# Value products of four heads in one slot instead of two, and five steps set into other slots

## The chip, the cores and the metric

One core of one Trainium2 chip. The metric is the device time of one execution in microseconds (us). The times shown are the median of three runs and their span. A profiled execution is one more run, taken by the hardware profiler; its trace is what the rows further down come from.

## What is computed

For 16 batches of a [128 tokens, 256 channels] input x, the reference does two residual steps:

```
x = x + tanh(g_xattn) * cross_attention(layernorm(x), ctx, mask, mask, Wq, bq, Wk, bk, Wv, bv)
x = x + tanh(g_ffn)   * causal_attention(layernorm(x), W_gate, W_qkv)
```

Cross attention takes x[b] as 128 channels by 256 positions. q, k and v are 128x128 projections of it and of the context, with 16 heads of 8 channels. dot = q k / sqrt(8) is masked with the product of two position masks (masked places get -1e6), softmax runs over 256 keys, and the values are summed with it. The causal part has 16 query heads of 16 channels and a single k and v for each token, chosen among 16 heads by the largest gate; softmax over 128 tokens with the causal mask.

## The kernel before, in words

The work is written out by hand for each engine: PE (matmuls), ACT (ScalarE), DVE (VectorE), POOL (GpSimd) and SP (the queue that issues the DMAs). Each engine runs its own list in order and waits on semaphores. `schedule` (L255) runs `cross_step(s)` for s = -4 to 17 and then `causal_step(s)`; the first causal steps are called from inside cross steps 14 to 17 (`joins`, L267).

A cross step has 16 slots, h = 0 to 15, one for each head, and several batches are in it at a time:

- Batch s+4 **enters**, while there is one (s = -4 to 11): DVE normalises x (`normalise`, slot 3), PE projects q and k (`project_qk`, L588, slot 5), ACT copies them out with their bias (`qk_raw`, slots 5 and 6), POOL multiplies with the mask (L511), ACT rounds to bf16 (the high level, slots 9 and 10), POOL takes the rest (L517), ACT rounds that (the middle level, slots 12 and 13), POOL takes the low level (L525). PE projects v (`project_v`, L598, slot 8), DVE adds its bias (slot 9) and POOL lays the values out (`place_values`, L467). SP writes the levels to DRAM and loads them back as `stacks`, in which every head's three levels stand on 54 rows.
- Batch s+1 has its **maxima** taken: in slot h PE multiplies the stacks of head h (`max_scores`, L611, two matmuls) into one of three PSUM banks, and DVE reduces it to a negative maximum for each row (L1091). PE may write a bank again when the reduction three slots earlier has read it (`max_free`, L605).
- Batch s has its 16 maxima split in two levels and transposed (`turn_max`, L619, slot 3); SP loads them into two more rows of the stacks.
- Batches s-1 and s have their **exponentials** taken, 11 slots behind (`LAG`): in slot h PE multiplies the stacks with the maxima's rows (`exp_scores`, L637, two matmuls) into one of two PSUM banks, and ACT takes exp of it into `probs` (L906). PE may write a bank again when the exponential two slots earlier is done (`exp_free`, L630). The matmuls of `max_scores` and `exp_scores` stand in opposite halves of PE's rows and run side by side.
- The **value product** (`value_product`, L645) sums values with these probabilities for a quad, that is, four heads, in fp32. Each of its 8 calls of mm is two instructions on PE. A call with t does half of the keys of a quad: four heads, eight instructions, into four groups of 32 PSUM partitions. It stands where the head's number in its quad, j, is 1 (t = 0) or 3 (t = 1), so in the slots 0, 2, 4, ... 14. All four quads of a batch gather in one bank, `BANK_PV`, which ACT copies to `pv_out` in slot 15, ahead of that slot's exponential.
- Batch s-2 is **finished**: PE turns pv_out (`turn_outputs`, L662, slot 0), DVE makes reciprocals (slot 2) and `attn_t` (L1061, slot 4, two products), PE turns it back (`turn_back`, L675, slot 6) and DVE adds it to x (L1136, slot 8).

In steps 4 to 7 PE also transposes one part each of the feed-forward weights (`turn_ffn_weights`, L682, slot 10), and ACT copies it out (`copy_ffn_weights`, L878, slot 12). The transposes use the same bank as `turn_outputs`, which waits in the next step for the copies (L731). DVE takes the moments of x of batch s+6 in slots 10 to 12.

The order within a slot on PE is: the four score matmuls, the value product, `turn_max`, the feed-forward transposes, the projections, `turn_outputs`, `turn_back`. On ACT: `pv_out` (slot 15), the exponential, the copy of the maxima (slot 3), the feed-forward copies, the copies of the entering batch. On DVE: the reduction, the moments, then the normalisation or v's sum, then the work on batch s-2.

Of the kernel before, what the change touches and what calls it, by code (L numbers as in the profile page):

```python
# [101 lines left out]
def flamingo_kernel(nc, x, ctx_in, mask, g_xattn, g_ffn, Wq, bq, Wk, bk, Wv, bv, W_gate, W_qkv, out):  # L102
# [4 lines left out]
    PT = C // P  # L107
# [15 lines left out]
    with ExitStack() as stack:  # L123
# [157 lines left out]
        def ffn_weights_due(s):  # L281

            return s.c - FFN_WEIGHTS if 0 <= s.c - FFN_WEIGHTS < 4 else None
# [284 lines left out]
        def _(pe):  # L568
# [129 lines left out]
            def cross_step(s):  # L698
                out_b, nxt = s + -2, s + 1
                if s.c == -1:  # L700
                    pe.wait_ge(S["maskcol_ready"], 1)
                for h in range(H):
                    b, e = lagged(s, h, LAG, H)
                    quad, j = divmod(e, GROUPS)
                    if live(nxt):
                        max_free(nxt, h)
                    if live(b):
                        exp_free(b, e)
                    for t in range(PT):
                        if live(nxt):  # L710
                            max_scores(nxt, h, t)
                        if live(b):
                            exp_scores(b, e, t)
                    if j % 2:
                        b, q = (b + -1, GROUPS - 1) if quad == 0 else (b, quad - 1)
                        if live(b):
                            value_product(b, q, j // 2)
                    if h == 3 and live(s):
                        turn_max(s)
                    if h == 10 and ffn_weights_due(s) is not None:  # L720
                        turn_ffn_weights(s, ffn_weights_due(s))
                    for new in entering(s):
                        if h == 5:
                            project_qk(new, s if live(s) else None)
                        if h == 8:
                            project_v(new)
                    if h == 7 and s.c == -4:
                        turn_mask()
                    if h == 0 and live(out_b):
                        if ffn_weights_due(s + -1) is not None:  # L730
                            pe.wait_ge(S["wf_copied"], PT + ffn_weights_due(s + -1))  # L731
                        turn_outputs(out_b)
                    if h == 6 and live(out_b):
                        turn_back(out_b)
                    if joins(s, h, JOIN_HEAD):
                        causal_step(Batch(s.c - JOIN))
# [113 lines left out]
        def _(act):  # L850
# [15 lines left out]
            def cross_step(s):  # L866
                before = s + -1

                def copy_max(b):
                    act.wait_ge(S["maxT_mm"], b.times(1, 1))  # L870

                    if b.c >= 1:
                        last = b + -1
                        act.wait_ge(max_in[last.slot()], last.uses(2 * DMA, 2 * DMA))
                    copy(max_rows[:, :], psum[0:MAX_LEVELS * H * PT, BANK_C, 0:P // 2].bitcast(BF16))\
                        .then_inc(S["maxT_copied"], 1)

                def copy_ffn_weights(part):  # L878
                    act.wait_ge(S["wf_transposed"], part + 1)
                    if part == 0:  # L880
                        for c in range(PT):

                            copy(wfT[:, c, 0:C].rearrange("p (d h) -> p h d", h=H),
                                 psum[:, BANK_D, c * C:(c + 1) * C].rearrange("p (h d) -> p h d", h=H),
                                 scale=FFN_SCALE).then_inc(S["wf_copied"], 1)
                    elif part < 3:
                        copy(wfT[:, :, part * C:(part + 1) * C],
                             psum[:, BANK_D, :].rearrange("p (c o) -> p c o", c=PT)).then_inc(S["wf_copied"], 1)
                    else:
                        copy(wgT[:, :, :], psum[:, BANK_D, 0:PT * H].rearrange("p (c h) -> p c h", c=PT))\  # L890
                            .then_inc(S["wf_copied"], 1)

                for h in range(H):
                    b, e = lagged(s, h, LAG, H)
                    quad, j = divmod(e, GROUPS)
                    if h == 15 and live(before):


                        act.wait_ge(S["pv_done"], before.times(4, 4))
                        copy(pv_out[:, :], psum[:, BANK_PV, :]).then_inc(S["pv_copied"], 1)  # L900
                    if live(b):
                        act.wait_ge(S["scores_exp"], b.times(H, e + 1))
                        if j == 0:

                            reached(act, S["pv_done"], b, 4, quad - 1)
                        nc.scalar.activation(probs[:, quad % 2, j, :], psum[:, bank_exp[e % 2], :], ACT.Exp)\  # L906
                            .then_inc(S["exp_done"], 1)
                    if h == 3 and live(s):
                        copy_max(s)
                    if h == 12 and ffn_weights_due(s) is not None:  # L910
                        copy_ffn_weights(ffn_weights_due(s))
                    for new in entering(s):
                        n = h - 5
                        if n in (0, 1):
                            if n == 0:
                                act.wait_ge(S["qk_mm"], new.times(1, 1))
                                if new.c == 0:
                                    act.wait_ge(S["bias_copied"], 2)
                            copy(qk_raw[:, n, :], psum[:, BANK_C, n * C:(n + 1) * C], bias=bias_col[:, n:n + 1],
                                 function=ACT.Identity).then_inc(S["qk_copied"], 1)  # L920
                        n = h - 9
                        if n in (0, 1):
                            if n == 0:
                                if new.c >= 2:
                                    last = new + -2
                                    act.wait_ge(levels_out[last.slot()], last.uses(LEVEL_DMAS * DMA, LEVEL_DMAS * DMA))
                                act.wait_ge(S["qk_masked"], new.times(1, 1))
                            copy(qk_levels[:, new.slot(), n, 0, :], qk_f[:, n, :]).then_inc(S["qk_high"], 1)
                        n = h - 12
                        if n in (0, 1):  # L930
                            if n == 0:
                                act.wait_ge(S["qk_resid"], new.times(1, 1))
                            copy(qk_levels[:, new.slot(), n, 1, :], qk_rest[:, n, :]).then_inc(S["qk_mid"], 1)
                    if h == 7 and s.c == -3:
                        act.wait_ge(S["qk_low"], 1)
                        write_k_levels(act, Batch(0))
                    if h == 7 and s.c == -4:
                        act.wait_ge(S["maskT_mm"], 1)
                        copy(mask_col[:, :], psum[:, bank_max[0], 0:B * PT]).then_inc(S["maskcol_ready"], 1)
                    if h == 15 and s.c == -3:  # L940
                        act.wait_ge(S["gates_in"], 2 * DMA)
                        nc.scalar.activation(gates[:, :], gates_in[:, :], ACT.Tanh).then_inc(S["tanh_done"], 1)
                    if joins(s, h, JOIN_HEAD):
                        causal_step(Batch(s.c - JOIN))
# [52 lines left out]
        def _(dve):  # L997
# [68 lines left out]
            def cross_step(s):  # L1066
# [21 lines left out]
                for h in range(H):  # L1088
# [5 lines left out]
                            .then_inc(S["max_taken"], 1)  # L1094
                    if joins(s, h, 12):
                        causal_step(Batch(s.c - JOIN))
                    if h in (10, 11, 12) and s.c > -4:
                        for b in moments_due(s):
                            stat = moments_part(h - 10, b, stat)
                    for new in entering(s):  # L1100
                        if h == 3:
                            dve.wait_ge(S["rstd_ready"], new.times(1, 1))
                            reached(dve, S["qk_mm"], new, 1)
                            normalise(new, xn, meanvar[:, new.slot(RING), :], rstd[:, new.slot(RING), :], S["xn_ready"])
                        if h == 9:
                            if new.c == 0:
                                dve.wait_ge(S["bv_in"], DMA)
                            dve.wait_ge(S["v_mm"], new.times(1, 1))
# [20 lines left out]
                    if h == 2 and live(out_b):  # L1129
                        norm = normalise_outputs(0, out_b)  # L1130
                        norm = normalise_outputs(1, out_b, norm)
                    if h == 4 and live(out_b):
                        normalise_outputs(2, out_b, norm)
                    if h == 8 and live(out_b):
                        dve.wait_ge(S["attnT_mm"], out_b.times(1, 1))
                        v.tensor_tensor(xs[:, out_b.index, :], psum[:, BANK_D, 0:C], xs[:, out_b.index, :], ALU.add)\  # L1136
                            .then_inc(S["x_updated"], 1)
# [158 lines left out]
```

## Time and profile before

| what | us |
|---|---|
| median of three runs | 435.19 |
| span of the three runs | 432.75 to 437.32 |
| profiled execution | 432.48 |
| its span, first to last instruction | 430.7 |

Mean granted TensorE clock of the profiled execution: 0.981 of full speed.

The span is the part that a trace shows; the 1.8 us around it belong to the execution's own time. The cross steps with their exponentials run from about 57 to 285 us, and the causal steps behind them to the end. In a trace row the first number is the start in us, the second the length; an entry x8 holds eight instructions, with the length from the first start to the last end. What stands in brackets is the time for which the engine had been idle, and what ended that.

### The profile page before, as it was taken

The page shows a single profiled execution, that of the slowest core. Times are in us where ns is not written, and L with a number is a line of the kernel's source. Part 1 is how long each engine was busy: PE and PEld are TensorE (multiplying, and loading weights), DVE is VectorE, ACT ScalarE, POOL GpSimd, SP SyncE. Part 2 cuts the span into 40 slices and gives each one's busy share as a digit, 9 for nine tenths or more (in the row PEclk, how much of TensorE's full clock was granted, in tenths as well). Part 3 has the DMA queues.
Part 4 walks back from the last instruction along what each step waited for, and adds up shares of the span by engine and source line. Part 5 has one row for each costly group of instructions (what it writes and reads, how often), then busy time and mean ns, then how long its engine had stood idle before and what let it go on. Part 6 is the DMA issues. An engine that isn't in the chain of part 4 may idle for free.

```text
span 430.7 us, 9255 instructions
## 1 busy us (share of the span) xinstructions
PE 366.8 (85%) x3206; PEld 171.6 (40%) x3206; DVE 342.2 (79%) x881; ACT 265.1 (62%) x620; POOL 167.3 (39%) x298
## 2 busy tenths in 40 slices
PE   3538669988898989988999969897999999999954
PEld 2313323433343434333433333444445545645521
DVE  5568757898889898898899962356999999999961
ACT  2322157788878887788788756653656555656542
POOL 1785313234323432344120001103566666556533
PEclk9999999999999999999999978999999999999995
DMA  4497796968645746566355002102233323423220
GB/s 125 124 186 177 130 201 168 192 136 170 167 119 127 173 119 172 121 152 145 104 111 120 4 2 48 40 24 57 57 85 100 91 70 98 106 70 99 70 62 24
DMA packets 61173, 46.82 MB, mean 109 GB/s; under 512 B 19174, under 2 KB 56504, under 8 KB 61128
## 3 DMA queue, kind: packets, MB, share of 16 engines
q1 hardware_dynamic: 59876, 45.65, 45.6%
q8 instruction: 26, 0.43, 0.5%
q10 hardware_dynamic: 1252, 0.59, 0.5%
q14 instruction: 19, 0.16, 0.1%
HBM read 27.84 MB, written 17.92 MB: 106 GB/s over the span
## 4 chain that ended last, share of the span: by engine, by line
PE 51%; ACT 13%; DVE 10%; issue 9%; DMA 6%; POOL 6%; SPq 4%; ACTq 0%; POOLq 0%; DVEq 0%
PE psum L654 8%; PE psum L750 7%; ACT probs L906 7%; PE psum L613 6%; PE psum L782 4%; DVE neg_max L1091 4%; PE psum L762 3%; DMA pairs<-qk_levels 3%; PE psum L786 3%; PE psum L639 3%; POOL qk_f L511 3%; PE psum L808 3%; POOL qk_rest L517 2%; PE psum L671 2%; PE psum L801 2%
## 5 line engine op out<-in xcount | busy, mean ns | idle before, releaser
L1091 DVE TENSOR_REDUCE neg_max<-psum 128x2 f32<-128x512 f32 x256 | 166.9, 682 | 29.7 <-PE psum L613 28.1
L906 ACT ACTIVATE probs<-psum 128x512 f32<-128x512 f32 x256 | 144.3, 597 | 40.3 <-PE psum L639 38.1
L613 PE MATMUL psum<-stacks 54*128 54x256 bf16 x512 | 95.0, 290 | 25.8 <-ACT probs L906 10.1
L639 PE MATMUL psum<-stacks 56*128 56x256 bf16 x512 | 92.4, 279 | 0.7
L654 PE MATMUL psum<-probs,v_cols 128*32 128x256 f32 x1024 | 82.9, 396 | 1.6 <-ACT pv_out L852 0.6
L613 PEld LDWEIGHTS psum<-stacks 54*128 54x128 bf16 x512 | 33.6, 96 | 90.1 <-issue 44.9
L511 POOL TENSOR_TENSOR qk_f<-qk_raw,mask_all 128x512 f32<-128x512 f32 x16 | 20.3, 1272 | 87.4 <-ACT qk_raw L852 87.4
L1192 DVE TENSOR_REDUCE neg_max_f<-psum 128x4 f32<-128x512 f32 x64 | 43.5, 686 | 8.8 <-PE psum L786 8.8
L542 POOL TENSOR_SCALAR_AFFINE_SELECT probs_f<-probs_f 128x512 f32<-128x512 f32 x64 | 40.7, 649 | 20.0 <-ACT probs_f L961 17.1
L961 ACT ACTIVATE probs_f<-psum 128x512 f32<-128x512 f32 x64 | 36.2, 595 | 3.9 <-PE psum L801 3.5
L639 PEld LDWEIGHTS psum<-stacks 56*128 56x128 bf16 x512 | 31.4, 95 | 9.1 <-ACT probs L906 5.3
L750 PE MATMUL psum<-wfT,xnT 128*128 128x512 f32 x64 | 32.4, 629 | 0.2 <-DVE kv_sel L1252 0.2
L654 PEld LDWEIGHTS psum<-probs,v_cols 128*32 128x32 f32 x1024 | 20.8, 108 | 29.5 <-issue 28.5
L465 POOL TENSOR_TENSOR rstd_f<-rstd_f,half_power 128x1 f32<-128x1 f32 x16 | 8.8, 550 | 58.0 <-DVE rstd_f L1040 58.0
L517 POOL TENSOR_TENSOR qk_rest<-qk_f,qk_levels 128x512 f32<-128x512 f32 x16 | 18.8, 1174 | 30.7 <-ACT qk_levels L852 30.7
L852 ACT ACTIVATE qk_raw<-psum,bias_col 128x256 f32<-128x256 f32 x32 | 14.6, 473 | 20.3 <-PE psum L595 20.3
L782 PE MATMUL psum<-causal_bf,ident_bf 128*128 128x512 bf16 x64 | 24.7, 387 | 2.6 <-DVE neg_max_f L1192 0.5
L801 PE MATMUL psum<-qf_stack,kf_stack 98*128 98x512 bf16 x64 | 24.2, 381 | 2.5 <-DMA qf_stack<-maxf_rows 1.4
L786 PE MATMUL psum<-kf_stack,qf_stack 96*128 96x128 bf16 x256 | 24.9, 219 | 0.0
L786 PEld LDWEIGHTS psum<-kf_stack,qf_stack 96*128 96x128 bf16 x256 | 19.8, 98 | 9.5
L525 POOL TENSOR_TENSOR qk_levels<-qk_rest,qk_levels 128x512 bf16<-128x512 f32 x16 | 18.5, 1154 | 11.5 <-ACT qk_levels L852 11.4
L553 POOL TENSOR_TENSOR qf_rest<-qf_f,qf_lev 128x256 f32<-128x256 f32 x16 | 10.7, 671 | 29.3 <-ACT qf_lev L852 29.3
(127 smaller groups left out, 565.6 us busy)
## 6 DMA issues: line engine op xcount, KB each, us to landing
stacks<-pairs SPq DMA_DIRECT2D x32, 384.0 KB
pairs<-qk_levels SPq DMA_DIRECT2D x31, 192.0 KB, 2.2
pairs<-qk_levels SPq DMA_DIRECT2D x31, 128.0 KB, 2.1
qf_levels<-qf_lev SPq DMA_DIRECT2D x32, 96.0 KB, 1.9
qf_stack<-qf_levels SPq DMA_DIRECT2D x16, 192.0 KB, 2.9
xs<-in_x SPq DMA_DIRECT2D x16, 128.0 KB, 4.2
ctx<-in_ctx SPq DMA_DIRECT2D x16, 128.0 KB, 2.2
mask_all<-in_mask_Bx1x_fk SPq DMA_DIRECT2D x16, 128.0 KB, 4.0
```

What stands on the lines that cost most here:

```text
L511: nc.gpsimd.tensor_tensor(qk_f[:, :, :], qk_raw[:, :, :], mask_all[:, new.slot(RING), :].unsqueeze(1).to_broadcast([P, 2, C]), ALU.mult).t ...
L542: nc.gpsimd.affine_select(out=part, in_=part, compare_op=ALU.is_ge, fill=0.0, base=0, pattern=[[0, GROUPS], [1, T]], channel_multiplier=-1)\
L613: last = mm(psum[:, bank_max[b.times(H, h) % len(bank_max)], t * C:(t + 1) * C], stacks[first:first + MAX_X, b.slot(RING), 0, h // 2, t * ...
L639: last = mm(psum[:, bank_exp[h % 2], t * C:(t + 1) * C], stacks[first:first + ROWS_X, b.slot(RING), 1, h // 2, t * P:(t + 1) * P], stacks[ ...
L654: last = mm(psum[j * 32:(j + 1) * 32, BANK_PV, region * C:(region + 1) * C], v_cols[:, b.slot(V_RING), t, GROUPS * quad + j, :], probs[:, ...
L750: last = mm(psum[:, BANK_A, :], xnT[:, c, :], wfT[:, c, C:3 * C], start=(c == 0), stop=(c == PT - 1))
L782: mm(psum[:, bank, :].rearrange("p (h t) -> p h t", h=GROUPS), ident_bf[:, :], causal_bf[:, :].unsqueeze(1).to_broadcast([P, GROUPS, T]), ...
L786: last = mm(psum[:, bank, j * T:(j + 1) * T], qf_stack[0:MAX_ROW, b.slot(RING), GROUPS * n + j, :], kf_stack[0:MAX_ROW, b.slot(RING), :], ...
L906: nc.scalar.activation(probs[:, quad % 2, j, :], psum[:, bank_exp[e % 2], :], ACT.Exp)\
L961: nc.scalar.activation(probs_f[:, s.slot(), n * BANK:(n + 1) * BANK], psum[:, bank_exp[n % 2], :], ACT.Exp).then_inc(S["f_exp_done"], 1)
L1091: v.tensor_reduce(out=neg_max[:, nxt.slot(), h % 2, h // 2 * PT:(h // 2 + 1) * PT], in_=psum[:, bank_max[nxt.times(H, h) % len(bank_max)], ...
L1192: v.tensor_reduce(out=neg_max_f[:, n * GROUPS:(n + 1) * GROUPS], in_=psum[:, bank_max_f[n % 2], :] .rearrange("p (h t) -> p h t", h=GROUPS ...
```

## The change

On PE the value product moves from j = 1 and 3 (eight instructions each) to j = 2 (both t, sixteen instructions), that is to the slots 1, 5, 9 and 13. The feed-forward transposes move from slot 10 to 14, the projection of q and k from 5 to 7, that of v from 8 to 11, turning back from 6 to 4. On ACT the feed-forward copies move from slot 12 to 15, the raw copies from 5 and 6 to 7 and 8, the high level from 9 and 10 to 10 and 11, the middle level from 12 and 13 to 13 and 14. On DVE the moments move from slots 10 to 12 to slots 9 to 11, v's sum from 9 to 13, attn_t from 4 to 3, and the addition to x from 8 to 6. POOL and SP keep their lists.

```
PE, cross_step
-                    if j % 2:
+                    if j == 2:
                         b, q = (b + -1, GROUPS - 1) if quad == 0 else (b, quad - 1)
                         if live(b):
-                            value_product(b, q, j // 2)
+                            for t in range(PT):
+                                value_product(b, q, t)
-                    if h == 10 and ffn_weights_due(s) is not None:
+                    if h == 14 and ffn_weights_due(s) is not None:
                         turn_ffn_weights(s, ffn_weights_due(s))
                     for new in entering(s):
-                        if h == 5:
+                        if h == 7:
                             project_qk(new, s if live(s) else None)
-                        if h == 8:
+                        if h == 11:
                             project_v(new)
-                    if h == 6 and live(out_b):
+                    if h == 4 and live(out_b):
                         turn_back(out_b)
ACT, cross_step
-                    if h == 12 and ffn_weights_due(s) is not None:
+                    if h == 15 and ffn_weights_due(s) is not None:
                         copy_ffn_weights(ffn_weights_due(s))
-                        n = h - 5
+                        n = h - 7
...
-                        n = h - 9
+                        n = h - 10
...
-                        n = h - 12
+                        n = h - 13
DVE, cross_step
-                    if h in (10, 11, 12) and s.c > -4:
+                    if h in (9, 10, 11) and s.c > -4:
                         for b in moments_due(s):
-                            stat = moments_part(h - 10, b, stat)
+                            stat = moments_part(h - 9, b, stat)
-                        if h == 9:
+                        if h == 13:
...
-                    if h == 4 and live(out_b):
+                    if h == 3 and live(out_b):
                         normalise_outputs(2, out_b, norm)
-                    if h == 8 and live(out_b):
+                    if h == 6 and live(out_b):
                         dve.wait_ge(S["attnT_mm"], out_b.times(1, 1))
```

## Rows read from the trace of the kernel before

**Rows 1.** Windows of steps 9, 12: length, busy PE, PEld, DVE, ACT, POOL, clock, DMA

```profile
176.61:190.78 14.17, 12.82 (x147) 5.45 (x144) 12.75 (x29) 11.15 (x25) 5.10 (x9) 1.00 0.59 143
219.11:230.61 11.50, 11.04 (x140) 4.17 (x136) 10.82 (x22) 9.30 (x19) 0.00 (x0) 1.00 0.33 83
```

**Rows 2.** Waits from 62 to 218 us: us in total, times, longest

```profile
ACT probs L906 <- PE psum L639: 22.8, 44, 1.0
DVE neg_max L1091 <- PE psum L613: 16.8, 31, 0.7
PE psum L613 <- ACT probs L906: 9.5, 28, 0.4
```

**Rows 3.** Timeline of PE, around step 9

```profile
175.56 0.27 PE L613 MATMUL psum<-stacks 54*128 54x256 bf16 x1 [0.40 <-ACT probs L906]
...
176.04 0.64 PE L654 MATMUL psum<-probs,v_cols 128*32 128x256 f32 x8
176.61 0.66 PE L671 MATMUL psum<-ident,pv_out 128*128 128x128 f32 x4
177.20 0.28 PE L613 MATMUL psum<-stacks 54*128 54x256 bf16 x1
...
177.44 0.27 PE L613 MATMUL psum<-stacks 54*128 54x256 bf16 x1
...
177.75 0.64 PE L654 MATMUL psum<-probs,v_cols 128*32 128x256 f32 x8
...
180.39 0.70 PE L594 MATMUL psum<-xn,wT 128*128 128x256 f32 x2 [0.20 <-DVE xn L1043]
...
182.34 0.44 PE L679 MATMUL psum<-ident,attn_t 128*128 128x128 f32 x2
182.71 0.28 PE L613 MATMUL psum<-stacks 54*128 54x256 bf16 x1
...
188.93 0.27 PE L613 MATMUL psum<-stacks 54*128 54x256 bf16 x1 [0.23 <-ACT probs L906]
```

**Rows 4.** Timeline of ACT, the same stretch

```profile
174.82 0.59 ACT L906 ACTIVATE probs<-psum 128x512 f32<-128x512 f32 x1
175.30 0.60 ACT L852 ACTIVATE pv_out<-psum 128x512 f32<-128x512 f32 x1
...
177.66 1.78 ACT L906 ACTIVATE probs<-psum 128x512 f32<-128x512 f32 x3 [0.79 <-PE psum L639]
...
182.40 0.48 ACT L852 ACTIVATE qk_raw<-psum,bias_col 128x256 f32<-128x256 f32 x1
...
185.42 0.41 ACT L852 ACTIVATE qk_levels<-qk_f 128x256 bf16<-128x256 f32 x1
...
187.89 0.42 ACT L852 ACTIVATE qk_levels<-qk_rest 128x256 bf16<-128x256 f32 x1 [0.29 <-POOL qk_rest L517]
```

**Rows 5.** Timeline of DVE, the same stretch

```profile
177.63 1.29 DVE L1091 TENSOR_REDUCE neg_max<-psum 128x2 f32<-128x512 f32 x2 [0.61 <-PE psum L613]
178.84 0.35 DVE L1051 RECIPROCAL recip<-psum 128x32 f32<-128x32 f32 x1
...
179.33 0.69 DVE L1091 TENSOR_REDUCE neg_max<-psum 128x2 f32<-128x512 f32 x1
179.93 0.40 DVE L1043 TENSOR_SCALAR xn<-xs,meanvar,rstd 128x256 f32<-128x256 f32 x1
...
180.85 0.48 DVE L1061 TENSOR_TENSOR attn_t<-psum,recip_g 128x128 f32<-128x128 f32 x2
```

**Rows 6.** Timeline of PE, the last value product

```profile
292.30 1.07 PE L654 MATMUL psum<-probs,v_cols 128*32 128x256 f32 x16
```

**Rows 7.** Timeline of POOL, step 9

```profile
182.96 1.28 POOL L511 TENSOR_TENSOR qk_f<-qk_raw,mask_all 128x512 f32<-128x512 f32 x1 [6.29 <-ACT qk_raw L852]
186.70 1.16 POOL L517 TENSOR_TENSOR qk_rest<-qk_f,qk_levels 128x512 f32<-128x512 f32 x1 [2.46 <-ACT qk_levels L852]
```

**Rows 8.** Timeline of ACT, the feed-forward copies of step 4

```profile
115.81 1.05 ACT L852 ACTIVATE wfT<-psum 128x256 f32<-128x256 f32 x2
```

## The prediction

> **What bounds the kernel now.** I read the windows first, one cross step at a time. A step in which a new batch enters (query and key projection, steps 2 to 11 at full work) takes 14.17 us, one without (steps 12 to 14) 11.50 [rows 1]. In both PE and DVE show over 10.8 us of work and ACT 9.3 to 11.2: three engines nearly full, none of them full. So the second view was the list of waits over the entering steps: ACT's exponentials wait for PE, DVE's reductions wait for PE, and PE waits for ACT [rows 2]. They hand work round a ring. The reader is to see there that no engine's sum sets the step; the hand-overs do. The third view was one step in order of time, engine by engine, to get the length of each hand-over.
>
> I number the 16 slots of a step 0 to 15 and call the four score matmuls of a slot G. From [rows 3], slot 0's G is at 175.56, slot 1's at 177.20, slot 2's at 177.44 and the projection of slot 5 at 180.39. What I take from the rows:
> - G to the next G: 0.24 (177.20 to 177.44). G to another kind of matmul behind it: 0.31 (177.44 to 177.75).
> - eight value-product instructions until the next work starts: 0.57 (176.04 to 176.61). Turning the outputs: 0.59 (176.61 to 177.20). Turning back: 0.37 (182.34 to 182.71).
> - G to its exponential: 0.46 (177.20, and 177.66 in [rows 4]). Exponential to the G two slots later, which needs its bank: 0.74 (174.82 to 175.56). What ACT does behind an exponential starts 0.48 later (174.82 to 175.30); between two exponentials I use 0.50.
> - G to its reduction on DVE: 0.43 (177.20, and 177.63 in [rows 5]). One reduction: 0.60 until DVE's next. The two reciprocal steps: 0.49 (178.84 to 179.33). The normalisation for the projection: 0.40, of which some 0.08 overlap the next, as a reduction's 0.68 do over 0.60. The two products that make attn_t: 0.48.
>
> **The value products.** Sixteen in a row stand once in the trace, behind the causal part, with 1.07 us busy [rows 6], against 0.64 for eight [rows 3]. So eight more add 0.43, and sixteen hold PE for 0.57 + 0.43 = 1.00. Bounds: 0.57 + 0.24 = 0.81, if only a G's worth were added, and 2 x 0.57 = 1.14, if nothing is saved; I take 1.00, from its own row. In PE's time alone a quad now costs 0.31 + 1.00 + 0.24 = 1.55 where two slots with eight cost 2 x 0.88 = 1.76: 0.21 saved. The row shows 0.24 from G to G and 0.31 from G into another form. The Trainium skill (TensorEngine Tiling (Array Packing), Key Properties) says that a change of tiling mode drains the array, and the change halves those switches; by that rule alone 64 quads would win time, and the trace agrees that a switch costs some 0.07 us at its entry.
>
> But G may run only two slots ahead of ACT, since there are two banks for exponentials. With a burst in slot A, the next G (B) comes 0.31 + 1.00 = 1.31 after A, C 0.24 behind it, D when B's exponential is through, B + 0.46 + 0.74 = B + 1.20, and the next A when C's is: C's exponential starts behind B's at B + 0.46 + 0.50, so B + 1.70. A quad takes 1.31 + 1.70 = 3.01 us wherever this ring binds. With bursts of eight the same ring gives two slots in d + 0.88, where d is how far the second G stands behind the first; the next second G comes at 1.70 again, so d = 1.70 - d - 0.88 = 0.41: 1.29, so 2.58 for a quad. ACT's four exponentials are 2.0 in both cases: in the long burst ACT runs dry. So the cover that hid the value products (exponentials queued ahead) is used up, and clustering costs up to 0.43 a quad where PE alone would win 0.21.
>
> **Turning back in slot 4 instead of 6.** PE then waits for attn_t before it may issue slot 5. DVE must do, behind slot 2's G: 0.43 + 0.60 (reduction 2) + 0.49 (reciprocals) + 0.60 (reduction 3) + 0.32 (normalisation, which stands ahead of it in slot 3) + 0.48 = 2.92, and some 0.05 of hand-over. PE gets there 1.05 us behind slot 2's G if nothing holds it, 1.5 if slot 4 waits for an exponential. So a new wait of 1.4 us (bounds 0, if DVE were ahead, which its dependence on slot 2's G excludes, and 1.9). Behind it on PE stand the G of slots 5 and on, so ACT and DVE run dry, and in an entering step the projection in slot 7. Before, slot 6 came late enough to hide it: attn_t began at 180.85 and the turn at 182.34 [rows 3, 5].
>
> **Projection in slot 7, and its chain.** From the projection to the next slot 0 a fixed chain runs: 2.01 to the second raw copy (180.39 to 182.40), 0.56 to POOL's masking, 1.28 of masking [rows 7], 0.03, from the first high copy to POOL's rest 1.28 (185.42 to 186.70), 1.16 and 0.03 to the first middle copy, 1.04 until G (187.89 to 188.93) [rows 3, 4, 7]: 7.39 us. Before, 9.33 passed there (180.39 to 189.72 as 175.56 and the step of 14.16 give it), so it had 1.9 of slack; the copies are now set closer to the projection, and the chain is what binds. That move by itself is a gain of 1.9, given back ahead of it.
>
> **The entering step, summed** from slot 0's G at 0. The last middle copy (0.31) now stands between the exponential of slot 14 and pv_out, so pv_out starts at -0.74 + 0.48 + 0.31 = 0.05 and PE turns the outputs 0.74 later (pv_out at 175.30, its reader at 176.04 [rows 3, 4]), at 0.79. Slot 1: 1.38. Burst from 1.69, slot 2: 2.69. attn_t ready and turned from 2.69 + 2.97 = 5.66 to 6.03, slot 5. Burst, slot 6: 7.34, slot 7: 7.58, projection: 7.89, next slot 0: 7.89 + 7.39 = 15.28. Against 14.17: +1.1. DVE (12.8 of work) and POOL stay under that. v's projection in slot 11, its sum in 13 and POOL's placing come later; they are used a step later at the earliest, so nothing waits. SP's queue takes the levels only in the next step, behind load_max, which waits for slot 3: nothing is moved past it, and no DMA is added.
>
> **The step without a new batch.** pv_out needs no middle copy: outputs turned at 0.48, slot 1 at 1.07, slot 2 at 2.38, attn_t (without the 0.32) turned from 5.03 to 5.40, slot 6 at 6.71, then by the ring slot 9 at 8.41, 10 at 9.72, 13 at 11.42, 14 at 12.73, and slot 0 at 12.73 + 1.20 = 13.93. Against 11.50: +2.4.
>
> **The feed-forward weights** (steps 4 to 7): their copies now follow the exponential of slot 15, and the next step's turning of the outputs waits for them, since they share a bank. That exponential starts at 0.53; the copy of the first part takes 1.05 [rows 8], so outputs turn at 2.2 instead of 0.8; two single copies cost some 1.0 each and the small one 0.5: 3.9. Before, the same copies held ACT in slot 12; I estimate 1.0 in all. Net +2.9 (0 to 4).
>
> **Sum.** 10 x 1.1 + 3 x 2.4 + 2.9 + 0.7 in each of the two steps with exponentials alone (two and a half quads of ring, less the turning that DVE then makes early) = 11 + 7.2 + 2.9 + 1.4 = 22.5 us. Steps 0 and 1, which start late for the DMA of the maxima, I leave as they are. The profiled execution took 432.5, so 455 by it; the median shown, 435.2, is 2.7 above it, and I forecast 456, between 455 and 458.
>
> **Rivals.**
> - Faster: PE's own work is the bound and the ring keeps up. Then each of 64 quads saves 0.21, 13 us, 419 by the profiled run. It decides if ACT and DVE hold enough backlog to outlast 1.31 us in every quad. For it: PE is the busiest engine of the step, and ACT and DVE wait for it [rows 1, 2]. Against it: PE waits for ACT too, and two banks are 1.0 us of exponentials. Chance 0.09.
> - The wait in slot 4 doesn't appear. Without its 1.4 an entering step is 13.9 (-0.3) and one without, where it is 1.1, 12.8 (+1.3): -3 + 3.9 + 2.9 + 1.4 = +5, 437 to 440. Against it: the 2.92 are all dependences in order. Chance 0.12; it would fall half within 1%.
> - Both costs come, but the step's end is looser than laid out, or the chain of POOL stretches behind delayed exponentials: +12 to +30. This belongs to the forecast. Chance of the forecast with it 0.75; beyond its upper end 0.04.
>
> The range reaches from 438, which takes in half of the second rival, to 466 (30 us above the median shown). A measurement of this kernel tells about 1% from no change, as 432.75 to 437.32 are its own spread. Faster by over 1%: 0.09. Within 1%: 0.08. Slower: 0.83.
>
> **What would show it.** Right: L654 in groups of sixteen with about 1.07 us; PE idle at the turning back, L679, behind DVE's attn_t by 1 to 1.5 us in each step; entering steps of about 15.3 and others of about 13.9; waits of ACT's exponentials and DVE's reductions for PE that have grown; the chain still through POOL's qk_f and qk_rest with no slack. Wrong: steps shorter than 14.17, no wait at L679, or PE's waits for ACT gone.

## The result and the profile after

The changed kernel took 474.58 us in the median of four runs (471.70 to 478.02) against 435.08 before: a ratio of 1.0925, with an interval of 1.0863 to 1.0988. So it is slower, as forecast, but by 39.5 us where the sum gave 22.5, and above the upper end of the range (466). Ratios, here and below, are of runs in the faster of the two states that executions of a kernel fall into; the medians of experiments 9 to 12 also hold runs in the slower one.

Windows of the kernel after: an entering step (9), the 3.25 us behind its wait at turning back, the rest of it, and a step without a new batch (13). Columns: length, busy time of PE, PEld, DVE, ACT and POOL with counts, granted TensorE clock, DMA share, GB/s.

```profile
199.41:216.34 16.93, 13.52 (x148) 6.19 (x151) 13.62 (x29) 11.37 (x24) 5.15 (x9) 0.90 0.51 118
203.85:207.10 3.25, 3.25 (x30) 1.18 (x29) 0.91 (x3) 0.76 (x2) 0.00 (x0) 0.53 0.45 128
207.10:216.34 9.24, 7.64 (x90) 3.90 (x92) 8.55 (x18) 8.23 (x18) 4.99 (x8) 1.00 0.75 164
265.14:279.10 13.96, 10.43 (x139) 4.72 (x143) 11.61 (x24) 9.39 (x18) 0.00 (x0) 1.00 0.05 11
```

They answer to [rows 1]: an entering step went from 14.17 to 16.93, one without from 11.50 to 13.96. The second line is what the prediction has nothing of: for 3.25 us PE runs at 0.53 of its clock, nearly all of it at the lower of its two levels (1.2 GHz), while DVE and ACT are busy for 0.91 and 0.76.

Waits of the kernel after, 62 to 250 us:

```profile
ACT probs L907 <- PE psum L639: 48.2, 43, 2.0
DVE neg_max L1092 <- PE psum L613: 38.7, 71, 1.7
...
PE psum L679 <- DVE attn_t L1062: 13.9, 10, 1.4
```

In the same window of the kernel before:

```profile
ACT probs L906 <- PE psum L639: 28.2, 55, 1.0
DVE neg_max L1091 <- PE psum L613: 17.8, 34, 0.7
```

ACT waits for PE 1.7 times as long as before, DVE 2.2 times, and PE has ten new waits of 1.4 us, one in each entering step.

Timeline of PE in the kernel after, step 9, the lines of slots 1, 4, 5, 7 and 9:

```profile
199.34 1.07 PE L654 MATMUL psum<-probs,v_cols 128*32 128x256 f32 x16
200.35 0.28 PE L613 MATMUL psum<-stacks 54*128 54x256 bf16 x1
...
203.33 0.59 PE L679 MATMUL psum<-ident,attn_t 128*128 128x128 f32 x2 [1.39 <-DVE attn_t L1062]
203.85 0.39 PE L613 MATMUL psum<-stacks 54*128 54x256 bf16 x1
...
204.39 1.93 PE L654 MATMUL psum<-probs,v_cols 128*32 128x256 f32 x16
206.26 0.39 PE L613 MATMUL psum<-stacks 54*128 54x256 bf16 x1
...
207.09 0.70 PE L594 MATMUL psum<-xn,wT 128*128 128x256 f32 x2
...
208.69 1.07 PE L654 MATMUL psum<-probs,v_cols 128*32 128x256 f32 x16
```

The burst in slot 1 holds PE for 1.01 (199.34 to 200.35), as taken. Turning back waits 1.39. Behind it everything on PE takes longer: turning back 0.52 to the next work instead of 0.37, a score matmul 0.39 instead of 0.28, and the burst of slot 5 takes 1.93 instead of 1.07. In slot 9 it is 1.07 again.

Eight of the ten entering steps go this way. In steps 4 and 6 the same wait is followed by a burst of 1.07 and the clock stays at 1.00; step 4:

```profile
116.57 0.44 PE L679 MATMUL psum<-ident,attn_t 128*128 128x128 f32 x2 [1.39 <-DVE attn_t L1062]
...
117.26 1.07 PE L654 MATMUL psum<-probs,v_cols 128*32 128x256 f32 x16
```

And step 12, the first without a new batch, has half clock behind its wait of 1.06 (0.62 from 253.8 to 257.5 us) and takes 14.93, while steps 13 and 14 with the same wait stay at 1.00.

### The profile page after: what moved, and what is told of

Its sections match the earlier page's. It is cut to its first block, busy times and chain, and to the rows that moved or that the text cites. A ratio compares the mean times of both kernels' runs of the same rounds, so it can differ in the third digit from the quotient of the medians.

```text
span 471.7 us, 9255 instructions
## 1 busy us (share of the span) xinstructions
PE 372.9 (79%) x3206; PEld 183.2 (39%) x3206; DVE 353.5 (75%) x881; ACT 268.2 (57%) x620; POOL 168.6 (36%) x298
## 4 chain that ended last, share of the span: by engine, by line
PE 52%; DVE 13%; ACT 10%; issue 8%; POOL 8%; DMA 4%; SPq 3%; ACTq 1%; POOLq 0%; DVEq 0%
PE psum L654 11%; PE psum L613 7%; PE psum L751 7%; DVE neg_max L1092 6%; PE psum L783 4%; POOL qk_f L511 4%; POOL qk_rest L517 3%; PE psum L763 3%; PE psum L787 3%; PE psum L809 2%; ACT qk_raw L853 2%; PE psum L671 2%; PE psum L639 2%; ACT probs L907 2%; ACT qk_levels L853 2%
## 5 line engine op out<-in xcount | busy, mean ns | idle before, releaser
L1092 DVE TENSOR_REDUCE neg_max<-psum 128x2 f32<-128x512 f32 x256 | 169.6, 685 | 55.4 <-PE psum L613 54.5
L613 PE MATMUL psum<-stacks 54*128 54x256 bf16 x512 | 99.7, 304 | 34.5 <-DVE neg_max L1092 17.9
L639 PE MATMUL psum<-stacks 56*128 56x256 bf16 x512 | 95.3, 293 | 3.1 <-ACT probs L907 2.9
L654 PE MATMUL psum<-probs,v_cols 128*32 128x256 f32 x1024 | 77.4, 425 | 0.0
L613 PEld LDWEIGHTS psum<-stacks 54*128 54x128 bf16 x512 | 35.8, 99 | 98.4 <-DVE neg_max L1092 59.1
L654 PEld LDWEIGHTS psum<-probs,v_cols 128*32 128x32 f32 x1024 | 28.5, 116 | 28.9 <-issue 16.9
L639 PEld LDWEIGHTS psum<-stacks 56*128 56x128 bf16 x512 | 33.6, 98 | 12.2 <-ACT probs L907 8.2
L679 PE MATMUL psum<-ident,attn_t 128*128 128x128 f32 x32 | 7.4, 317 | 18.3 <-DVE attn_t L1062 18.3
```

The costliest lines, as they stand in the source:

```text
L613: last = mm(psum[:, bank_max[b.times(H, h) % len(bank_max)], t * C:(t + 1) * C], stacks[first:first + MAX_X, b.slot(RING), 0, h // 2, t * ...
L639: last = mm(psum[:, bank_exp[h % 2], t * C:(t + 1) * C], stacks[first:first + ROWS_X, b.slot(RING), 1, h // 2, t * P:(t + 1) * P], stacks[ ...
L654: last = mm(psum[j * 32:(j + 1) * 32, BANK_PV, region * C:(region + 1) * C], v_cols[:, b.slot(V_RING), t, GROUPS * quad + j, :], probs[:, ...
L1092: v.tensor_reduce(out=neg_max[:, nxt.slot(), h % 2, h // 2 * PT:(h // 2 + 1) * PT], in_=psum[:, bank_max[nxt.times(H, h) % len(bank_max)], ...
```

## The experiments

Two theories stood at the start. A: the wait at turning back is followed by a stretch at half the clock, and this is what the sum lacks. B: the burst of sixteen brings the half clock or the loss by itself. Each ratio is to runs of the kernel before on the same chip; clock is the granted one from 78 to 250 us, and the last two columns are the lengths of an entering step and of one without, read from the traces.

| kernel | median us | ratio to before, interval | clock | entering | without |
|---|---|---|---|---|---|
| after | 474.58 | 1.0925 (1.0863 to 1.0988) | 0.91 | 16.93 | 13.96 |
| 1 turning back late | 444.62 | 1.0206 (1.0132 to 1.0280) | 1.00 | 14.22 | 12.84 |
| 2 work in the wait | 462.96 | 1.0619 (1.0525 to 1.0714) | 0.98 | 15.41 | 14.18 |
| 3 burst alone | 443.41 | 1.0190 (1.0116 to 1.0263) | 1.00 | 14.48 | 12.83 |
| 4 moves without burst | 446.32 | 1.0235 (1.0145 to 1.0325) | 0.99 | 14.89 | 12.13 |
| 5 turning back alone | 443.27 | 1.0195 (1.0118 to 1.0272) | 1.00 | 14.99 | 12.13 |
| 6 longer wait, no burst | 468.28 | 1.0750 (1.0666 to 1.0833) | 0.90 | 16.92 | 12.73 |
| 7 shorter wait, burst | 468.95 | 1.0766 (1.0668 to 1.0864) | 0.92 | 15.08 or 16.6 | 13.96 |
| 8 weights back | 441.70 | 1.0133 (1.0049 to 1.0217) | 1.00 | 14.22 | 12.83 |
| 9 projections late | 436.01 | 0.9965 (0.9913 to 1.0017) | 1.00 | 14.02 | 11.50 |
| 10 projections one later | 434.05 | 0.9959 (0.9912 to 1.0007) | 1.00 | 14.02 | 11.50 |
| 11 late, no cast | 434.40 | 0.9951 (0.9905 to 0.9997) | 1.00 | 14.02 | 11.50 |
| 12 one later, no cast | 435.93 | 0.9989 (0.9945 to 1.0033) | 1.00 | 14.03 | 11.50 |

**1. Turning back late.** Against the kernel after:

```
-                    if h == 4 and live(out_b):
+                    if h == 6 and live(out_b):
                         turn_back(out_b)
-                    if h == 6 and live(out_b):
+                    if h == 8 and live(out_b):
                         dve.wait_ge(S["attnT_mm"], out_b.times(1, 1))
```

> The changed kernel, with turning back in slot 6 and the addition to x in slot 8 as before (attn_t stays in slot 3). Theory A: the wait of 1.39 us at turning back is followed by some 3 us at half the TensorE clock in each entering step, and the two are what the change costs most. Then no idle time at L679, a clock of 1.00 from 80 to 250 us, entering steps of about 14.1, others of about 12.8, and a time of 442 us (438 to 447). Theory B: the burst of sixteen in slot 5 brings the half clock by itself, or the ring of two banks costs most. Then the clock stays under 0.95 there and the time over 458.

Measured 444.62, clock 1.00. Slot 1's bursts in the chain that ended last, two steps:

```profile
194.10 1.00 PE psum L654 x16
...
208.32 1.00 PE psum L654 x16
...
222.54 1.00 PE psum L654 x16
```

14.22 apart where 14.1 was laid out; steps without a new batch take 12.84 (laid out: 12.8). With every burst in place, the half clock is gone when the wait is. The wait and what follows it make 30 of the 39.5 us: B falls.

**2. Work in the wait.** Two matmuls are added; their result is not used.

```
 def turn_back(b):
+    pe.wait_ge(S["maxT_copied"], min(b.c + 3, B))
+    if b.c + 3 <= B:
+        for n in (3, 2):
+            mm(psum[:, BANK_C, 0:n * P], ident[:, :], wT[:, 0:n, :].rearrange("p n c -> p (n c)"),
+               start=True, stop=True)
     pe.wait_ge(S["attn_normed"], b.times(1, 1))
```

> The changed kernel, with two extra fp32 matmuls of 384 and 256 columns (about 1.3 us, into a bank that is free there, their result unused) on PE ahead of turning back, so that PE works where it waited. Theory A: the clock stays at 1.00 in slot 5, its burst takes 1.07 instead of 1.93, entering steps fall from 16.93 to about 15.3 (the 15.28 of the prediction), and the time falls by 14 to 18 us to about 458. Theory B: the half clock comes from the burst in slot 5; the time stays within 3 us of 474.6 or grows.

Timeline of PE in this kernel, step 10 (L680 is the added work, L684 turns back):

```profile
221.47 1.07 PE L654 MATMUL psum<-probs,v_cols 128*32 128x256 f32 x16
...
224.22 1.34 PE L680 MATMUL psum<-wT,ident 128*128 128x384 f32 x4 [0.15 <-ACT max_rows L858]
225.45 0.44 PE L684 MATMUL psum<-ident,attn_t 128*128 128x128 f32 x2
226.15 1.07 PE L654 MATMUL psum<-probs,v_cols 128*32 128x256 f32 x16
```

Turning back comes as late as before, but the burst behind it takes 1.07 again. Entering steps are 15.41, against the 15.28 of the prediction, and the median falls by 11.6 us. It was to fall by 14 to 18. But steps 4 and 6 had nothing to win, as their wait brought no half clock in the changed kernel either: they take 16.72 and 16.32 here, 16.73 and 16.32 there. And step 8 wins 0.58 only, because the burst of slot 1 takes 1.77 here, behind another wait of PE, 0.88 for the weights' copies. Useless work makes the kernel faster here; so what followed the wait was not owed to the burst, nor to anything that DVE or ACT did.

**3. Burst alone.** The kernel before, with the diff's five lines on `value_product` and nothing else.

> The kernel before, with the value products alone in slots 1, 5, 9 and 13, sixteen at a time. Theory A and the ring: entering steps of about 14.3 against 14.17, others of 12.8 against 11.5, no idle time at L679, clock 1.00 from 80 to 250 us, 442 us (437 to 446). Theory B: half clock behind the burst in slot 5 in each step, over 455. If PE's own work were the bound: 422.

Measured 443.41: 14.48 and 12.83 a step, clock 1.00. This is the price of the ring with two banks by itself, 1.9%, where PE's own work says that it should gain; the ring's layout gave 12.8 for a step without a new batch. A version with more banks was not tried. The first rival is dead.

**4. Moves without burst.** The kernel after, with `if j % 2:` and `value_product(b, q, j // 2)` again.

> The changed kernel, with the value products as before (eight instructions, slots 0, 2, ... 14). The wait at turning back stays, at about 1.0 us, since attn_t still comes 2.9 us behind slot 2. Theory A: with the wait alone 445 us at full clock (entering steps of 14.7, others of about 12), and 455 to 462 if a wait of 1.0 is enough for the half clock. Theory B: without the burst the clock stays at 1.00 and the time is at most 446.

Measured 446.32; the wait is 0.92 in nine of the ten entering steps, and none of these is followed by half clock. The one fall (0.57 from 166 to 170 us) comes ahead of turning the outputs, where no wait of PE is longer than 0.40.

**5. Turning back alone.** The kernel before, with turning back in slot 4, attn_t in 3 and the addition in 6.

> The kernel before, with turning back alone in slot 4, attn_t in slot 3 and the addition to x in slot 6. Laid out as in the prediction: PE waits about 1.0 us for attn_t in each step, entering steps of 14.4 to 14.9, others of about 12.0, 441 us (438 to 446), with the clock at 1.00, as the kernel with all moves and no burst showed 0.92 us of wait without a fall. If a wait of this length brings the half clock here: over 450.

Measured 443.27: 14.99 and 12.13 a step, clock 1.00, wait 0.92. So 1.9% for the burst and 1.95% for the wait, each at full clock; together they would be some 17 us, and the change costs 39.5.

**6. A longer wait without the burst.** Experiment 4 with attn_t one reduction later:

```
-                    if h == 3 and live(out_b):
+                    if h == 4 and live(out_b):
                         normalise_outputs(2, out_b, norm)
```

> The kernel with all moves and value products of eight, now with attn_t behind the reduction of slot 4 instead of slot 3, so that the wait at turning back grows from 0.92 to about 1.5 us without any burst. Theory A (the length of the wait brings the half clock): a granted clock of about 0.5 behind the wait in most entering steps, entering steps of 16 or more, 465 us (458 to 472). Theory B (it takes the burst as well): clock 1.00, entering steps of 15.5, 454 us (450 to 457).

Timeline of PE in this kernel, then windows of it behind two of the waits:

```profile
199.42 0.64 PE L654 MATMUL psum<-probs,v_cols 128*32 128x256 f32 x8
...
201.57 0.44 PE L679 MATMUL psum<-ident,attn_t 128*128 128x128 f32 x2 [1.51 <-DVE attn_t L1061]
...
202.67 1.08 PE L654 MATMUL psum<-probs,v_cols 128*32 128x256 f32 x8
```

```profile
99.50:103.00 3.50, 3.48 (x24) 1.48 (x25) 2.11 (x4) 1.55 (x3) 0.00 (x0) 0.55 0.76 226
...
201.50:205.00 3.50, 3.43 (x24) 1.54 (x25) 2.31 (x5) 1.68 (x3) 0.00 (x0) 0.60 0.74 220
```

Measured 468.28. A wait of 1.51 instead of 0.92 brings the half clock with value products of eight, which then take 1.08 instead of 0.64. 0.6 us more to wait cost 22 us in all. Again it is eight of the ten entering steps; steps 6 and 8, with waits of 1.52 and 1.61, stay at 1.00. With experiments 1 and 2 this shows that PE's idle time at this place brings the half clock, with or without bursts, though not each time.

**7. A shorter wait with the burst.** The kernel after, with DVE's two pieces of slot 3 swapped:

```
+                    if h == 3 and live(out_b):
+                        normalise_outputs(2, out_b, norm)
                     for new in entering(s):
                         if h == 3:
...
-                    if h == 3 and live(out_b):
-                        normalise_outputs(2, out_b, norm)
```

> The changed kernel with one swap on DVE: in slot 3 attn_t is made ahead of the normalisation (0.32 us) instead of behind it. No work is taken away. Theory A (the length of the wait at turning back decides on the half clock): the wait falls from 1.39 to about 1.07, as in the steps without a new batch, whose clock stayed at 1.00; entering steps fall from 16.93 to about 15.0, and the time by 17 to 21 us to about 456. If every wait behind slot 4 brings the half clock in an entering step, or the burst does: a fall of 3 us at most.

A miss. The wait fell to 1.06 as laid out, but the median only to 468.95. Timeline of PE in this kernel, turning back in steps 9 and 10:

```profile
193.76 1.07 PE L654 MATMUL psum<-probs,v_cols 128*32 128x256 f32 x16
...
197.42 0.44 PE L679 MATMUL psum<-ident,attn_t 128*128 128x128 f32 x2 [1.06 <-DVE attn_t L1062]
198.11 1.07 PE L654 MATMUL psum<-probs,v_cols 128*32 128x256 f32 x16
...
208.84 1.07 PE L654 MATMUL psum<-probs,v_cols 128*32 128x256 f32 x16
...
212.50 0.54 PE L679 MATMUL psum<-ident,attn_t 128*128 128x128 f32 x2 [1.06 <-DVE attn_t L1062]
213.52 1.93 PE L654 MATMUL psum<-probs,v_cols 128*32 128x256 f32 x16
...
225.45 1.07 PE L654 MATMUL psum<-probs,v_cols 128*32 128x256 f32 x16
```

The same wait of 1.06 is followed once by a burst at full clock and a step of 15.08 (laid out: 15.0), and a step later by one at half clock and a step of 16.61. Six of the ten entering steps went the second way, and step 12 too. So it is not that a wait above some length brings the half clock and one below doesn't: at 1.06 some of them do. What tells one such wait from the next stays open.

**8. Weights back.** Experiment 1 with the feed-forward weights in slots 10 and 12 again.

> The kernel with turning back late (first experiment), now also with the feed-forward weights in slots 10 and 12 as before. In its trace the four steps behind the weights were 15.55, 15.13, 15.13 and 14.73 against 14.22 us. If the copies behind the exponential of slot 15 hold up the turning of the outputs, those steps fall to about 14.5 and the time by 2.5 to 3 us; if the weights cost the same wherever they stand, the time stays.

Turning the outputs in steps 5 to 7, first with the weights late (experiment 1), then with them back:

```profile
119.69 0.66 PE L671 MATMUL psum<-ident,pv_out 128*128 128x128 f32 x4 [1.71 <-ACT wfT L853]
...
120.60 1.07 PE L654 MATMUL psum<-probs,v_cols 128*32 128x256 f32 x16
...
134.82 0.66 PE L671 MATMUL psum<-ident,pv_out 128*128 128x128 f32 x4 [1.28 <-ACT wfT L853]
...
149.95 0.66 PE L671 MATMUL psum<-ident,pv_out 128*128 128x128 f32 x4 [1.28 <-ACT wfT L853]
```

```profile
121.42 0.63 PE L671 MATMUL psum<-ident,pv_out 128*128 128x128 f32 x4 [0.40 <-ACT pv_out L853]
...
135.67 0.63 PE L671 MATMUL psum<-ident,pv_out 128*128 128x128 f32 x4 [0.40 <-ACT pv_out L853]
...
149.92 0.63 PE L671 MATMUL psum<-ident,pv_out 128*128 128x128 f32 x4 [0.40 <-ACT pv_out L853]
```

PE waits for the copies no longer, the steps fall from 15.13 to 14.25, and the median from 444.62 to 441.70: the 2.9 us of the prediction. In experiment 1 none of these waits is followed by half clock, not even the one of 1.71: the burst behind it takes 1.07.

**9 and 10. Projections late.** The kernel before with the projections and their copies moved, once as in the change (with the moments, v's sum and attn_t) and once by a single slot (q and k in 6, v in 9, its sum in 11, attn_t in 3; the levels stay).

> The kernel before, with only the projections and their copies moved as in the change (slots 7 and 11, copies 7, 8, 10, 11, 13, 14, v's sum 13, moments 9 to 11, attn_t 3), value products of eight, turning back in 6, feed-forward weights in 10 and 12. If the chain behind the projection had 1.9 us of slack before, the layout gives entering steps of 13.7 against 14.17 and others of 11.5: 431 us, a ratio of 0.99. If DVE or the exponentials set the step instead: 435.

> The kernel before, with q and k projected in slot 6 and copied in 6 and 7, v in 9 with its sum in 11, attn_t in 3; the levels stay in 9, 10, 12 and 13, so that pv_out doesn't wait for the last middle copy. The layout gives entering steps of 13.5 to 13.8: 429 to 431 us, a ratio of 0.985 to 0.99. If the step's end is set by the exponentials and DVE: 14.1 and 435.

Both give steps of 14.02, and ratios whose intervals hold 1 (0.9965 and 0.9959). The laid-out 13.7 doesn't come. One candidate is DVE's cast of the maxima to bf16. DVE and POOL at the end of a step, projections late:

```profile
188.29 1.06 DVE L1029 CAST max_levels<-neg_max 128x32 bf16<-128x32 f32 x1
189.38 0.19 DVE L1031 TENSOR_TENSOR max_levels<-neg_max,max_levels 128x32 bf16<-128x32 f32 x1
```

```profile
188.16 1.16 POOL L525 TENSOR_TENSOR qk_levels<-qk_rest,qk_levels 128x512 bf16<-128x512 f32 x1
```

DVE's cast of 32 columns takes 1.06 us and ends where POOL's low level does (189.35 and 189.32); in the kernel before it took 0.29 in the middle, and 0.18 without POOL. With the later copies POOL's operation comes just when the cast is due. The chain that ended last goes another way; its main pieces in step 10 of the same kernel:

```profile
189.35 0.58 PE psum L671 x4
...
194.55 0.63 PE psum L594 x2
...
197.05 1.27 POOL qk_f L511
...
199.70 1.17 POOL qk_rest L517
...
202.09 0.49 ACT pv_out L852
...
203.36 0.59 PE psum L671 x4
```

From turning the outputs to the projection PE works without a gap worth naming, and from there the projection's chain leads to pv_out and the next turning. Nothing of DVE stands in this chain in any entering step of the two kernels.

**11 and 12. No cast.** Both with the first level written by another instruction:

```
-                    return chain.mark(v.tensor_copy(levels[0], neg))
+                    return chain.mark(v.tensor_tensor(levels[0], neg, neg, ALU.max))
```

> The kernel with late projections, with one more edit: the first level of the maxima is written by a tensor_tensor (maximum of the maxima with themselves) in place of a cast. In the trace with late projections that cast took 1.06 us in the middle, against 0.29 before and 0.18 alone, and ended with POOL's low level (L525) each time. Theory C (the cast waits for POOL to end, and this ate the gain of the move): the first level takes about 0.2 us, entering steps fall from 14.02 to 13.3 to 13.7, ratio to before 0.98 to 0.99. If the cast isn't on the path: 14.0 and 0.996.

> The kernel with projections one slot later, with the same edit. There the cast took 0.29 us. Theory C gives little: entering steps from 14.02 to 13.9 at best, ratio 0.99 to 0.996. If something else than the cast and POOL holds the step's end, no change.

Steps of 14.02 and 14.03, ratios 0.9951 and 0.9989. The new instruction waits just the same. DVE and POOL in experiment 11:

```profile
189.70 1.08 DVE L1029 TENSOR_TENSOR max_levels<-neg_max 128x32 bf16<-128x32 f32 x1
```

```profile
189.57 1.16 POOL L525 TENSOR_TENSOR qk_levels<-qk_rest,qk_levels 128x512 bf16<-128x512 f32 x1
```

So the wait hangs on POOL's operation and not on the cast, and since the edit didn't remove it, these two runs don't test whether it holds the step at 14.02. Experiment 10, where the cast took 0.29 and the step is the same, speaks against it, and so do the chains that ended last, which pass by DVE in these two kernels as well. No version here beats the kernel before by an amount that is worth naming; the best, 0.9951, ends its interval at 0.9997.

## Why the prediction was wrong, step by step

- **The burst, 1.00 us and the ring.** Right. 1.01 to the next work at full clock. The steps without a new batch, which are the ring and the wait and nothing else, take 13.96 where 13.93 was laid out (step 12, with half clock, 14.93). Alone, the burst costs 1.9% (experiment 3), and TensorE's saving of 0.21 a quad never reaches the time.
- **The wait at turning back, 1.4 and 1.1.** Right: 1.39, and 1.07 in steps without a new batch. The second rival, that it doesn't appear, is out.
- **The entering step, summed to 15.28.** This is the step that failed. It gives every instruction on PE its length at full clock, also those behind the new wait. With the wait filled (experiment 2) the step is 15.41, with a shorter wait and full clock 15.08 where 15.28 - 0.32 = 14.96 was laid out: the layout itself holds within 0.13. In the changed kernel it is 16.93, 1.65 more, because PE falls to half its clock for some 3 us behind the wait; the burst of slot 5 alone grows by 0.86. Eight of the ten entering steps go this way, and step 5 a second time, behind its wait for the weights. By the profiled runs the change costs 41.0 us, 18.5 more than the sum: 15.0 of them lie in the entering steps (28.9 where 13.9 was laid out, weights included), 1.0 in step 12, and the other 2.4 ahead of step 2 and behind step 13, where nothing was tried apart. The prediction named the wait, and that DVE and ACT run dry in it, and never asked what idle PE does to PE's own speed; no rival had it. The granted clock was 1.00 in both windows of [rows 1], but the kernel before has a stretch where it is not: at 255.37 us PE ends a wait of 2.81, and the clock is 0.50 up to 260 us.

```profile
255.00:260.00 5.00, 4.16 (x15) 3.35 (x16) 0.50 (x3) 0.89 (x4) 0.00 (x0) 0.50 0.01 3
```

- **The clock.** The granted clock is 0.53 in the 3.25 us behind the wait and 1.00 after them. The Trainium skill (TensorE: Matmul & The Clock Gate, What's actually happening) says that the lower level is the default and that PE's recent activity releases it; the trace agrees, and experiment 2, which adds work without use and wins 11.6 us, agrees best. A sum by that rule would have had the half clock as a rival.
- **The feed-forward weights, +2.9.** Right in size: 2.9 by the medians of experiments 1 and 8, and PE's wait of 1.28 to 1.71 stands where it was said to be. In the changed kernel the wait of 1.71 is followed by half clock, the burst of slot 1 in step 5 taking 1.93; in experiment 1 the same wait is not.
- **The projection's chain.** The chain of 7.39 us holds: experiment 1, whose step hangs on it, takes 14.22 where 14.08 comes of it. In experiment 9 slot 0's scores follow the projection by 7.45 (194.48 to 201.93). The move by itself, "a gain of 1.9, given back ahead of it", gives 0.15 a step (14.02 against 14.17): from the projection to the next turning of the outputs 1.58 is won (10.39 to 8.81), and from that turning to the projection 1.42 is lost (3.78 to 5.20), since PE now has two slots more to do there.
- **The two steps with exponentials alone, +1.4**, were not tried by themselves.
- **The time of the whole.** Burst 1.9% and wait 1.95%, tried apart, leave the clock at 1.00. Together they make the wait longer, 1.39 instead of 0.92, and the half clock that follows turns it into 9.25%. The parts don't add up, since the clock answers to what they do together.

## What to carry to other kernels

When a change adds a wait on TensorE, price not only the wait but also what stands behind it at half clock: here 1.4 us of idle time cost another 1.6 in most of the steps. Before clustering matmuls to save switches, lay out the ring of buffers between TensorE and the engine that drains it: here, with two banks, bursts of 1.0 us in place of 0.57 cost more than the switches that they saved. An operand that a dependence chain on another engine must make ready deserves a slot count of that chain (here 2.92 us behind slot 2) before its reader is moved forward.

## What the runs showed of the hardware

- Waits of PE at turning back, in kernels that keep it busy else, were followed by some 3 us at half clock in part of the entering steps: 1.39 in eight of ten, 1.51 to 1.61 in eight of ten (bursts of eight), 1.06 in six of ten, 0.92 in none of nineteen (experiments 4 and 5). The wait of 1.71 for the weights' copies was followed by it in the changed kernel and in experiments 2 and 7, and not in experiment 1; one of 0.88 was in experiment 2, and not in the changed kernel. So the length of the wait alone does not decide, and what else does stays open. Filled with matmuls whose result nobody reads, the wait at turning back brought no fall in any step.
- A DVE instruction on 32 columns from SBUF took 1.06 us in place of 0.18 while POOL's operation on 512 columns ran, and ended with it, as a cast and as a tensor_tensor alike; DVE's reductions out of PSUM ran beside POOL's work at 0.69. The Trainium skill (Perfetto Trace Analysis, Optimizing Scalar/DVE Operations) says that GpSimd and VectorE share a read port of SBUF, and that a VectorE operation that uses two ports holds it as an exclusive lock. The trace agrees that one of these two instructions waits for the other; here it is VectorE's, begun 0.13 us behind GpSimd's, that ends with the other (189.35 and 189.32 us).
